# Time projection as 128 channels plus paired 64-channel tails, bias copied into the banks first, time groups staged a step sooner

## The edit

The time projection had contracted 128 channels and then 64 channels plus a row of ones that carries the bias. Now ACT copies the bias into banks Y0 and Y1 ahead of it, the 128 channels of both tiles go between the main and the tail part of the Q and K product, and the two 64-channel tails follow on the two halves of the rows. To leave Y0 and Y1 to it, the space projection and the turned MLP rows move to X1 and the turned space rows to X0 (outside of the closing steps), with waits to match, and `qk_main` goes tile by tile. SP stages a time group three steps ahead, in front of `set_apart`; the staged rows of the time projection take three DMAs instead of one, and the row of ones is gone.

```diff
 class Step:
-        self.next, self.new, ... = (... for d in (2, 1, 0, -1, -2))
+        self.far, self.new, ... = (... for d in (3, 1, 0, -1, -2))
+        def row_bank(g):
+            return Y0 if g.in_closing else X1
 # SP
             def step(s):
-                if s.next and s.next.kind == "t":
-                    stage_time(s.next)
                 if s.coming:
                     stage_space(s.coming)
+                if s.far and s.far.kind == "t" and not s.last_v:
+                    stage_time(s.far)
                 if s.old_t:
                     set_apart(sp, s.old, range(TSEQ))
                 load_weights(s)
+                if s.far and s.far.kind == "t" and s.last_v:
+                    stage_time(s.far)
 # PE
-            def turn_space(g):
+            def turn_space(g, mlp, new):
                 pe.wait_ge(xnd["s"], g.N + 1)
-                turn("s", g, Y1)
+                pe.wait_ge(v_cp, new.att)
+                if mlp and mlp.c != 0:
+                    pe.wait_ge(gelu_done, mlp.N)
+                turn("s", g, X0)
-            def qk_main(g):
+            def qk_main(g, mlp, prev_proj):
...
+                if prev_proj:
+                    pe.wait_ge(x_cp["s"], prev_proj.N + 1)
...
-                for m in range(3):
-                    for t in range(GT):
+                for t in range(GT):
+                    if t == 1 and mlp and not mlp.in_closing:
+                        pe.wait_ge(res["s"], mlp.N + 1)
+                    for m in range(3):
                         pe.matmul(bank(X0 + t, m * P, (m + 1) * P), ...
+            def projection_main(g):
+                pe.wait_ge(s_wb, (g.l + 1) * (16 * WB_DMAS))
+                pe.wait_ge(s_ostage[g.u], (g.l * (GROUPS // 2) + g.half + 1) * (16 * STAGE_DMAS))
+                pe.wait_ge(bias_in, g.N + 1)
+                for t in range(GT):
+                    pe.matmul(bank(Y0 + t, 0, D), ostage[g.u][:, t * P:(t + 1) * P], wo["t"][:, 0, :],
+                              start=False, stop=False, skip_group_check=True)
+            def projection_tail(g):
+                for t in range(GT):
+                    mm = pe.matmul(bank(Y0 + t, 0, D), ostage[g.u][tail(t), GTOK:GTOK + P], wo["t"][tail(t), 1, :],
+                                   start=False, stop=True, skip_group_check=True)
+                mm.then_inc(wo_mm["t"], 1)
-            def out_projection_space(g):
+            def out_projection_space(g, new):
...
+                if new and not g.in_closing:
+                    pe.wait_ge(v_cp, new.att)
...
 # PE, step
                 if s.new:
-                    qk_main(s.new)
+                    qk_main(s.new, s.mlp, s.prev_proj)
                     if s.new.apart:
                         v_main(s.new, True)
+                    if s.proj:
+                        projection_main(s.proj)
                     qk_tail(s.new)
                     if s.new.apart:
                         v_tail(s.new)
+                    if s.proj:
+                        projection_tail(s.proj)
...
-                if s.proj and s.mlp:
-                    out_projection_time(s.proj)
 # ACT
+            def bias_of(g, mlp):
+                act.wait_ge(s_wb, (g.l + 1) * (16 * WB_DMAS))
...
+                act.copy(two_banks(Y0, 0, D), bo_t[:, :]. ... .to_broadcast([P, GT, D])).then_inc(bias_in, 1)
             def step(s):
+                if s.proj:
+                    bias_of(s.proj, s.mlp)
                 if s.prev_proj:
                     ln_copy("s", s.prev_proj)
```

More of the change, by code:

```diff
@@ L116, in att, with in_closing @@
     @property
+    def in_closing(self):
+        return self.c >= GROUPS - 2
+    @property
     def att(self):
@@ L132, in __init__ @@
     def __init__(self, l, k):
-        self.next, self.new, self.now, self.old, self.old2 = (self.attention(l, k + d) for d in (2, 1, 0, -1, -2))
+        self.far, self.new, self.now, self.old, self.old2 = (self.attention(l, k + d) for d in (3, 1, 0, -1, -2))
         self.coming, self.proj, self.prev_proj = (self.row(l, k - GROUPS + d) for d in (4, 3, 2))
@@ L150, in __init__ @@
         self.alone = self.closing and not self.old_s
+        self.last_v = self.now_s and self.now.c >= GROUPS - 3
         self.first_s, self.second_s = k == GROUPS, k == GROUPS + 1
@@ L217, in build @@
         x3 = sb("x3", [P, GTOK + P])
-        ostage = [sb(f"ostage{u}", [P, 2, GTOK]) for u in range(2)]
+        ostage = [sb(f"ostage{u}", [P, GTOK + P]) for u in range(2)]
         os_ = [sb(f"os{u}", [P, 2, GTOK]) for u in range(2)]
@@ L254, in build @@
         b2 = sb("b2", [P, D])
+        bo_t = sb("bo_t", [P, D])
         gains = sb("gains", [P, 6, LAYERS, 2])
@@ L286, in build @@
         s_cbuild = sem("constants_step")
-        s_ones = sem("ones_row_ready")
         s_gn = sem("groupnorm_step")
@@ L303, in build @@
         av_mm, o_cp = sem("attention_output"), sem("attention_copied")
+        bias_in = sem("time_bias_in_banks")
         wo_mm = {k: sem(f"out_projection_{k}") for k in "ts"}
@@ L317, in build @@
         QKV_DMAS = 12
-        WT_DMAS, WB_DMAS, WM_DMAS = QKV_DMAS, QKV_DMAS + 5, 10
+        WT_DMAS, WB_DMAS, WM_DMAS = QKV_DMAS, QKV_DMAS + 6, 10
         STAGE_DMAS = 3
-        ONES_PARTS = 2
         GAIN_DMAS = 18
@@ L349, in load_wo @@
                 queue.dma_start(wo["t"][:, 0, :], wide("Wo_t", l, 0, P)).then_inc(s_wb, 16)
-                queue.dma_start(wo["t"][0:TAIL, 1, :], wide("Wo_t", l, P, D)).then_inc(s_wb, 16)
-                queue.dma_start(wo["t"][TAIL:TAIL + 1, 1, :], w["bo_t"][bass.ds(l, 1), :]).then_inc(s_wb, 16)
+                for t in range(GT):
+                    queue.dma_start(wo["t"][tail(t), 1, :], wide("Wo_t", l, P, D)).then_inc(s_wb, 16)
+                queue.dma_start(bo_t[:, :], w["bo_t"][bass.ds(l, 1), :].to_broadcast([P, D])).then_inc(s_wb, 16)
             else:
@@ L454, in stage_space @@
                     apart(sp)
[L455 to L458, removed]
+                tokens = ot_all[:, :, bass.ds(g.n * GTOK, GTOK)]
+                sp.dma_start(ostage[g.u][:, 0:GTOK], tokens[:, 0, :]).then_inc(s_ostage[g.u], 16)
+                for t in range(GT):
+                    sp.dma_start(ostage[g.u][tail(t), GTOK:GTOK + P], tokens[tail(1), 1, t * P:(t + 1) * P])\
+                      .then_inc(s_ostage[g.u], 16)
             def step(s):
-                if s.next and s.next.kind == "t":
-                    stage_time(s.next)
                 if s.coming:
                     stage_space(s.coming)
+                if s.far and s.far.kind == "t" and not s.last_v:
+                    stage_time(s.far)
                 if s.old_t:
@@ L467, in step @@
                 load_weights(s)
-            stage_time(Group(0, "t", 0, 0))
+                if s.far and s.far.kind == "t" and s.last_v:
+                    stage_time(s.far)
+            for c in range(2):
+                stage_time(Group(0, "t", 0, c))
             all_layers(sp, step)
@@ L533, in turn_end_alone, with turn_mlp @@
                 turn("t", g, Y0)
-            def turn_mlp(g):
+            def turn_mlp(g, new):
                 pe.wait_ge(xnd["2"], g.N + 1)
-                turn("2", g, Y0)
-            def turn_space(g):
+                if not g.in_closing and new:
+                    pe.wait_ge(qk_cp, new.att + 1)
+                turn("2", g, row_bank(g))
+            def turn_space(g, mlp, new):
                 pe.wait_ge(xnd["s"], g.N + 1)
-                turn("s", g, Y1)
+                pe.wait_ge(v_cp, new.att)
+                if mlp and mlp.c != 0:
+                    pe.wait_ge(gelu_done, mlp.N)
+                turn("s", g, X0)
             def source(g):
                 return stage[g.u]
-            def qk_main(g):
+            def qk_main(g, mlp, prev_proj):
                 if g.kind == "t":
@@ L670, in weights_v_time @@
                 mm.then_inc(av_mm, 2)
-            def out_projection(kind, g, src, dst):
+            def projection_main(g):
+                pe.wait_ge(s_wb, (g.l + 1) * (16 * WB_DMAS))
+                pe.wait_ge(s_ostage[g.u], (g.l * (GROUPS // 2) + g.half + 1) * (16 * STAGE_DMAS))
+                pe.wait_ge(bias_in, g.N + 1)
                 for t in range(GT):
[L674 to L687, removed]
-            def out_projection_space(g):
+                    pe.matmul(bank(Y0 + t, 0, D), ostage[g.u][:, t * P:(t + 1) * P], wo["t"][:, 0, :],
+                              start=False, stop=False, skip_group_check=True)
+            def projection_tail(g):
+                for t in range(GT):
+                    mm = pe.matmul(bank(Y0 + t, 0, D), ostage[g.u][tail(t), GTOK:GTOK + P], wo["t"][tail(t), 1, :],
+                                   start=False, stop=True, skip_group_check=True)
+                mm.then_inc(wo_mm["t"], 1)
+            def out_projection_space(g, new):
                 pe.wait_ge(o_cp, g.tile(GT - 1) + 1)
@@ L692, in out_projection_space @@
                     pe.wait_ge(gelu_done, g.N)
```

(60 more changed lines are left out.)

## The computation

```python
x0 = group_norm(x, 32 groups)
h = x0
for each of 4 layers:
    h = h + attention(layer_norm(h), over="time")  @ Wo_t + bo_t   # 12 heads of 16
    h = h + attention(layer_norm(h), over="space") @ Wo_s + bo_s
    h = h + gelu(layer_norm(h) @ W1 + b1) @ W2 + b2                # 192 -> 768 -> 192
out = x + h
```

## The kernel as it stood

| | before |
|---|---|
| time, median of 3 runs | 1845.42 us (1843.43 to 1848.67) |
| time of the profiled execution | 1849.25 us, span 1847.5 us |
| PE busy | 1712.7 us, 93% of the span |
| PEld busy | 1495.0 us, 81% |
| DVE busy | 1256.3 us, 68% |
| ACT busy | 1233.6 us, 67% |
| POOL busy | 731.9 us, 40% |
| time projection on PE (L676, `wo_t`) | 100.5 us, 512 records |
| granted TensorE clock, mean | 0.977 |

### Its profile

The page is one execution under the profiler, slowest core; times in us unless marked ns, Lnnn a source line. Parts: engine busy times, 40 slices in busy tenths (PEclk is TensorE's granted clock), DMA queues, the critical chain, the costliest instruction groups (busy, mean ns, idle before and its releaser), DMA issues. The chain is left out here.

```text
span 1847.5 us, 56084 instructions
## 1 busy us (share of the span) xinstructions
PE 1712.7 (93%) x21952; PEld 1495.0 (81%) x21952; DVE 1256.3 (68%) x2664; ACT 1233.6 (67%) x3205; POOL 731.9 (40%) x1372
## 2 busy tenths in 40 slices
PE   6688899999998889999999889999999898999996
PEld 3477789889887779899887778899888777899886
DVE  4656887776645787777755687777764578777761
ACT  2455677777755677777856567777766567777761
POOL 4566432332336632332335652332334653232310
PEclk8699999999999999999999999999999999999997
DMA  4034200000014310000003420000001432001000
GB/s 98 21 87 118 75 19 13 13 13 9 27 40 117 96 43 13 13 19 2 26 23 92 115 69 13 13 19 7 9 27 48 118 98 87 13 19 44 14 14 14
DMA packets 89364, 79.41 MB, mean 43 GB/s; under 512 B 22536, under 2 KB 80912, under 8 KB 89104
## 3 DMA queue, kind: packets, MB, share of 16 engines
q1 hardware_dynamic: 81992, 69.35, 13.8%
q10 hardware_dynamic: 7112, 6.49, 1.2%
HBM read 18.13 MB, written 3.15 MB: 12 GB/s over the span
## 5 line engine op out<-in xcount | busy, mean ns | idle before, releaser
L1347 POOL TENSOR_SCALAR kbd<-k,mask 128x256 f32<-128x256 f32 (+1 forms) x1024 | 416.3, 428 | 161.3 <-ACT q L1111 161.1
L734 PE MATMUL ps<-w,gt 128*128 128x192 f32 x1536 | 275.5, 338 | 3.4 <-ACT gt L1172 2.0
L921 DVE TENSOR_TENSOR h<-h,ps 128x384 f32<-128x384 f32 x192 | 105.8, 551 | 246.3 <-PE ps L734 206.8
L734 PEld LDWEIGHTS ps<-w,gt 128*128 128x128 f32 x1536 | 257.5, 196 | 9.6 <-issue 2.3
L1135 ACT ACTIVATE p<-p 128x768 f32<-128x768 f32 x192 | 162.0, 846 | 133.8 <-DVE p L948 132.6
L956 DVE TENSOR_REDUCE sm<-p 128x12 f32<-128x768 f32 (+1 forms) x192 | 182.0, 948 | 89.9 <-ACT p L1135 89.8
L1338 POOL TENSOR_TENSOR rstd_t<-ve_t,mhalf 128x2 f32<-128x2 f32 x64 | 44.9, 702 | 453.4 <-DVE ve_t L890 453.4
L937 DVE TENSOR_REDUCE mx<-ps 128x12 f32<-128x768 f32 (+1 forms) x192 | 181.6, 946 | 39.1 <-PE ps L613 36.8
L717 PEld LDWEIGHTS ps<-x,w 128*128 128x128 f32 x1536 | 176.7, 192 | 21.6 <-issue 15.4
L948 DVE TENSOR_TENSOR p<-ps,mx 128x768 f32<-128x768 f32 x192 | 183.8, 957 | 11.0
L717 PE MATMUL ps<-x,w 128*128 128x128 f32 x1536 | 187.6, 279 | 0.0
(11 more groups left out here) (99 smaller groups left out, 3318.9 us busy)
## 6 DMA issues: line engine op xcount, KB each, us to landing
ptt<-p SPq DMA_DIRECT2D x256, 96.0 KB
ostage<-ot_all SPq DMA_DIRECT2D x64, 256.0 KB, 2.5
stage<-xt_all SPq DMA_DIRECT2D x64, 128.0 KB, 2.1
stage<-xt_all SPq DMA_DIRECT2D x128, 32.0 KB, 1.9
w<-in_L_conv_W ACTq DMA_DIRECT2D x20, 192.0 KB, 2.6
h<-in_x SPq DMA_DIRECT2D x8, 384.0 KB, 7.0
xt_all<-in_x SPq DMA_DIRECT2D x1, 3072.0 KB, 13.6
out<-h SPq DMA_DIRECT2D x16, 192.0 KB, 2.0
```

The source lines that it names most:

```text
L734: mm = pe.matmul(bank(O0, t * D, (t + 1) * D), gt[g.u][:, m, t * P:(t + 1) * P], w2[:, m, :], start=(m == 0), stop=(m == MT - 1))
L1347: ins = pool.tensor_scalar(kb[:, j, :], k[:, :], mask[:, j:j + 1], 0.0, ALU.mult, ALU.add)
```

## Measured

Run time went up by 7.2%.

The changed kernel takes 1977.34 us (median of 4 runs, 1972.9 to 1983.98), the kernel before 1847.05 us beside it: a ratio of 1.072, 95% interval 1.0694 to 1.0746, or 130 us slower. The profiled execution has a span of 1982.2 us against 1847.5 us.

A forecast was written before the change was run, and what follows sets the result against it. PE was taken to bound the kernel where the change acts, hardly idling in the MLP steps. The terms 34 + 22 + 10 - 20 - 21 gave +25 us, so 1870 us, range 1838 to 1892 us.

The forecast's parts named there:

- The direction: Whole kernel: forecast slower by over 0.3%, chance 0.68; within 0.3% 0.12; faster by over 0.3% 0.2.
- the main mechanism: Before the Q and K product: PE waits until ACT has copied the turned space rows out of X0; 34 + 22 us.
- The stall in the MLP steps: Q and K product in 12 MLP steps of each of 4 layers: about 0.7 us waiting for ACT's copy, 34 us.
- The steps before the MLP: Four earlier steps of each layer: row copy, bias copy and ACT's backlog delay the product about 1.4 us, 22 us in all.
- The late V copy: Space projection: the V copy it awaits comes later, costing 0.2 us in 48 steps, 10 us.
- Staging, 20 us gained: Time rows staged a step sooner, ahead of the ptt transfers: most of PE's 24.7 us wait goes, about 20 us.
- The paired tails, 0.33 us a step in 64 steps, 21 us gained: Time projection: half its 1.28 us of weight loads stays, tails take 0.31 us; saves about 0.33 us a step, 21 us.

## Afterwards

### Why the prediction was wrong

The forecast was a slowdown of 25 us, to 1870 us and at most 1892; measured were 1977 us. The direction held, and so did the main mechanism, a wait for ACT in front of the Q and K product. But two costs were far too small, the slow clock stood in no term, and of the two gains one did not come at all and the other only in part.

**The main cause** is that the turned space rows moved into X0, the bank that the Q and K product writes next, so that PE waits for ACT's copy of them in each step that turns such rows. With this move alone, the kernel before took 1934.46 instead of 1843.48 us: 91 us. In the changed kernel without its bias copy, taking the rows out of X0 again gave back 67 us (1944.26 to 1877.51). Two lesser causes stand beside it: the bias copy on ACT (33 us: 1977.34 to 1944.26 when it is left out), and the space projection in X1, which waits for the V copy (29 us: 1877.51 to 1848.55 when it goes back to Y0). The three differences follow one another from 1977 to 1849 us, so that they add up to the slowdown shows only that what is left of the change costs nothing on balance; in another order the sizes differ, as 91 and 67 us for the same move show. The two lesser ones are 27 and 33 us if the ratios to the kernel before, measured beside each run, are taken instead of the medians.

The Trainium skill's page "PSUM — Partial Sum Buffer", section "PSUM bank collisions raise a hardware error", has the rule that semaphores guard PSUM by bank and quadrant, not by address. The kernels keep to it: with the bias copy left out and the rows put into Y0 and Y1 beside the projection's columns, the two share banks but no column, and the projection still waited for ACT's copy, 6.5 us in all. In X0 the rows and the product take the same columns, and the wait came to 66.4 us in the changed kernel. No run here shows a collision.

- *The stall in the MLP steps.* The forecast had the Q and K product wait 0.7 us for the copy in 48 MLP steps, 34 us. In a steady step the trace shows 0.63 us of waiting, as forecast. The price of the move was somewhat higher: with the rows in X0 alone a steady step grew from 19.75 to 20.61 us, and the 48 MLP steps by 49 us.
- *The steps before the MLP.* The forecast had the same wait at 1.4 us in 16 steps, 22 us. This is the first step that failed, as a size. These steps grew by 57.3 us over four layers, 3.6 us a step. The wait came to 1.7 to 3.0 us in the second layer, since ACT's output copies and the bias copy stand ahead of the row copy. And the first time projection of a layer waited 3.2 us for its bias, which the forecast had priced only inside the row copy's delay; behind that wait PE ran at half clock, and this one step grew from 8.9 to 15.9 us.
- *The late V copy.* The forecast had the space projection wait 0.2 us for it in 48 steps, 10 us. This is the second failure. The steps in which the MLP starts grew by 52.8 us. The forecast looked at the steady step, where 4 us of matmuls (`mlp_down`) cover the V copy, and where the wait was mostly nothing; in the first two MLP steps of a layer no such matmuls stand there yet, and PE waits 2.4 to 2.9 us.
- *The clock.* It stood in no term of the forecast. In the second layer of the kernel before, all these steps ran at a granted clock of 1.00; in the changed kernel the four steps before the MLP ran at 0.93 and the three in which it starts at 0.85, among idle times of PE that were not there before. PE's busy time rose by 28.7 us (1712.7 to 1741.4) although the time projection's own rows fell from 100.5 to 91.6 us (58.8 + 32.8). After the first wait for the bias the projection's four weight loads took 1.14 us, at a granted clock of 0.50, and 0.63 us in a steady step. The page "TensorE: Matmul & The Clock Gate" of the Trainium skill, section "Part 1: The HAM clock gate", names two levels, 1.2 and 2.4 GHz, the lower one after idleness; the trace agrees here, as these loads, at 0.50, stand behind 3.35 us of idle weight loads.
- *Staging, 20 us gained.* The third failure, of reasoning rather than size: with the kernel before staging a step sooner and nothing else changed, it took 1847.41 us, no gain against 1843.48. The wait for staged rows was real, but the loop of softmax through DVE, ACT and POOL takes 6.87 us from one group to the next with either order of staging, so the time moved to PE's next wait, that for the weights that are set apart (`ptt`): 25.4 instead of 8.3 us.
- *The paired tails, 0.33 us a step in 64 steps, 21 us gained.* Right as a local price: 0.94 against 1.28 us of weight loads. With all banks as before, the tails and the new order kept and no bias added, the steady MLP steps of the first three layers took 19.43 instead of 19.75 us, 0.32 us less. But in the fourth layer, where they had taken 19.31 us, they took 19.43 us too, and the 16 steps before the MLP gained nothing; so the 36 steady steps gained 7.6 us. The whole kernel was level with the one before (1.0014), as the steps in which the MLP starts kept 10.1 us.

Most of these 10.1 us is the same kind of wait once more: with the old banks the time projection, which has moved ahead of the scores, waits for ACT's copy of the turned rows, 9.7 us in the steps in which the MLP starts, against 1.6 us in the kernel before. That the place in the order is the reason is read from the trace; no run put the projection back behind the scores.

What stays open: how much of the 130 us is waiting and how much slow clock, and what holds the steady steps of all four layers at 19.43 us.

### What to carry to other kernels

When a result moves into a bank that the next product uses, price the copy that empties it in every kind of step, the first and last of a stage above all: a wait that steady steps hide behind other matmuls stands bare where those matmuls have not begun, and slow clock can come on top. The same wait placed behind independent work (here 1.4 us of the Q and K product) came to 6.5 us in all instead of 60.7; behind a late copy it still cost 1.5 us a time. And a wait of the busiest engine for a transfer is a gain only if no loop of other engines has the same period: look at the starts of one instruction of such a loop from group to group before counting it.

### What the runs showed of the hardware

Idle times of 2 to 3 us were followed by half rate (a granted clock of 0.50) in some places and by full rate in others. After 3.19 us of idle matmul rows the time projection's four weight loads took 1.14 us instead of 0.63; after 2.02 us in the next step the Q and K product's twelve still took their 1.41 us. The idle times just before do not decide it alone: in the first layer of the changed kernel as in the second PE idles for 2.97 us before the Q and K product ahead of the first MLP step, then for 0.83, 0.36, 0.98, 0.55 and 0.32 us; the first layer went on at a granted clock of 1.00 (232.25 to 237.31), the second at 0.50 (697.46 to 709.39). The space projection's wait for the copy of V that comes next, 2.42 and 2.44 us, was followed by the same two levels. Nor does it take one long idle time: with the space rows in X0 as the only change, the clock went from 1.00 (648.00 to 650.36) to 0.63 in the Q and K product behind an idle time of 1.29 us (650.39 to 652.60). No run here separates what decides it.

In the second layer's three steps in which the MLP starts, the granted clock was 0.85 on average and PE's busy time 7.5 us longer for the same work, about half of the 13.9 us by which that stretch grew.
